# ffn1's weights held over both passes, and four smaller moves, in a macaron layer stack on one Trainium2 core

## The edit

1. `ffn1` and `attend_and_ffn1` become one stage, `ffn1_twice`. The weights w1, w2, b1, b2 lie in a scope around both passes and are loaded once, in the first prepare. In attend SP's four loads and VectorE's four halvings are gone.
2. In `experts` VectorE's step begins with the output of slot t-4, in both kinds of stage.
3. In `prepare` the rows are normalised by ScalarE: x * rstd + shift, as an activation with a scale and a bias for each row. GpSimd computes shift = -mean * rstd with two more small operations. ScalarE's step is normalise(g), copy(g-1), keep(g-2). VectorE keeps the additions and the statistics, and waits for the rstd of group g-2 before statistics(g).
4. `store` is gone. The last experts program has the additions behind VectorE's loop and the output DMAs behind SP's loads of the outputs, with no block boundary between.

```diff
@@ prepare
-            for g in range(NG + 1):
-                if g < NG:
-                    statistics(g)
-                if g:
-                    normalise(g - 1)
+            for g in range(NG):
+                dve.wait_ge(rstd_ready.sem, rstd_ready.at(g - 1))
+                statistics(g)
...
+                nc.gpsimd.tensor_scalar(shift[:, r, :], mv[:, r, :, 0], -1.0, None, ALU.mult).then_inc(pool_own.sem, 1)
+                pool.wait_ge(pool_own.sem, pool_own.at(3 * g + 2))
+                nc.gpsimd.tensor_tensor(rstd[:, r, :], rstd[:, r, :], k.minus_half[:, 0:GRP], ALU.pow).then_inc(pool_own.sem, 1)
+                pool.wait_ge(pool_own.sem, pool_own.at(3 * g + 3))
+                nc.gpsimd.tensor_tensor(shift[:, r, :], shift[:, r, :], rstd[:, r, :], ALU.mult).then_inc(rstd_ready.sem, 1)
...
+            def normalise(g):
+                r = g % 2
+                act.wait_ge(rstd_ready.sem, rstd_ready.at(g + 1))
+                for j in range(GRP):
+                    t = g * GRP + j
+                    ins = nc.scalar.activation(xn[:, t, :], x[:, t * D:(t + 1) * D], ACT.Identity,
+                                               scale=rstd[:, r, j:j + 1], bias=shift[:, r, j:j + 1])
+                ins.then_inc(xn_ready.sem, 1)
...
-            for g in range(NG + 1):
+            for g in range(NG + 2):
                 if g < NG:
-                    copy(g)
-                if g and nr:
-                    keep(g - 1)
+                    normalise(g)
+                if 0 <= g - 1 < NG:
+                    copy(g - 1)
+                if g >= 2 and nr:
+                    keep(g - 2)
@@ experts
             if not by_token:
                 bring_back(k, sp, top)
+            if out is not None:
+                store_groups(k, sp, out)
...
                 if top == 1:
+                    if at(4):
+                        output(*at(4))
                     if at(0):
                         weights(*at(0), expert(0))
                     if at(2):
                         gated(*at(2))
+                else:
                     if at(4):
-                        output(*at(4))
-                else:
+                        output_biased(*at(4), expert(4))
                     if at(1):
                         bias(*at(1), expert(1))
                     if at(2):
                         silu(*at(2), expert(2))
-                    if at(4):
-                        output_biased(*at(4), expert(4))
             rounds(dve, slots, LEADS, RING, step, reader(mybir.EngineType.DVE))
+            if out is not None:
+                for g in range(NG):
+                    take_back(k, dve, g, top)
@@ attend
-                wait(sp, added, GRP)
-                for dst, src in expert_loads:
-                    sp.dma_start(dst, src, allow_slow_non_contiguous=True).then_inc(expert_in.sem, 16)
...
-                    if n == SCALE2:
-                        wait(dve, expert_in, len(expert_loads))
-                        for e in range(1, NE, 2):
-
-                            V.tensor_scalar(k.w2[:, e], k.w2[:, e], 0.5, None, ALU.mult).then_inc(scaled.sem, 1)
@@ store becomes store_groups, called by experts
+    for g in range(NG):
+        sp.wait_ge(k.added.sem, k.added.at(g + 1))
+        sp.dma_start(by_group[:, g], k.x[:, g * GRP * D:(g + 1) * GRP * D].rearrange("p (j d) -> p j d", j=GRP)
+                     ).then_inc(k.out_stored.sem, 16)
+    sp.wait_ge(k.out_stored.sem, k.out_stored.at(NG))
@@ stages
+def ffn1_twice(k, w, out):
+
+    with ExitStack() as outer:
+        prepare(k, k.wg1[:, :], NE, ffn1_weights(k, k.scope(outer), w), True)
+        with ExitStack() as stack:
+            ffn1_passes(k, k.scope(stack), True, True)
+        attend(k, w)
+        with ExitStack() as stack:
+            ffn1_passes(k, k.scope(stack), False, False, out)
```

More of the change, by code:

```diff
@@ L13 @@
 ds = bass.ds
-STAGES = ("ffn0", "mamba", "ffn0", "ffn1", "attn and ffn1")
+STAGES = ("ffn0", "mamba", "ffn0", "ffn1, attn, ffn1")
 P = 128
@@ L763, in shared, with experts @@
     close_places(k, NG, 1)
-def experts(k, top, slots, early=0, by_token=False):
+def experts(k, top, slots, early=0, by_token=False, out=None):
     nc = k.nc
@@ L986, in experts, with attend @@
     k.pending = top
-def attend(k, w, expert_loads):
+    if out is not None:
+        k.out_stored.close(NG)
+def attend(k, w):
     nc = k.nc
@@ L1061, in attend @@
         END = 4 * NG + 9
-        SCALE2 = 20
         def group_behind(when, n):
@@ L1427, in attend, with mamba @@
             s.close(2 * GRP)
-def mamba(k, w):
+def mamba(k, w, out):
     nc = k.nc
@@ L2165, in _, with store_groups @@
             do(V.memset(k.carry[:, :].rearrange("p (e t) -> p e t", e=NE)[:, :, 0:1], 0.0))
-def store(k, out):
-    nc = k.nc
-    top = k.pending
-    out_stored = k.counter("output_stored", 16)
+def store_groups(k, sp, out):
     by_group = out.rearrange("b t d -> (b t) d").rearrange("(g j p) d -> p g j d", p=P, j=GRP)
-    k.start()
-    with nc.Block() as block:
-        @block.vector
-        def _(dve):
-            for g in range(NG):
-                take_back(k, dve, g, top)
-        @block.sync
-        def _(sp):
-            for g in range(NG):
-                sp.wait_ge(k.added.sem, k.added.at(g + 1))
-                sp.dma_start(by_group[:, g], k.x[:, g * GRP * D:(g + 1) * GRP * D].rearrange("p (j d) -> p j d", j=GRP)
-                             ).then_inc(out_stored.sem, 16)
-            sp.wait_ge(out_stored.sem, out_stored.at(NG))
+    for g in range(NG):
[3 more added lines that the diff above has]
+    sp.wait_ge(k.out_stored.sem, k.out_stored.at(NG))
 EARLY = 16
@@ L2199, in macaron, with ffn0 @@
         for stage in STAGES:
-            {"ffn0": ffn0, "ffn1": ffn1, "attn and ffn1": attend_and_ffn1, "mamba": mamba}[stage](k, w)
-        store(k, out)
-def ffn0(k, w):
+            {"ffn0": ffn0, "ffn1, attn, ffn1": ffn1_twice, "mamba": mamba}[stage](k, w, out)
+def ffn0(k, w, out):
     with ExitStack() as stack:
@@ L2235, in ffn1_weights, with ffn1_passes @@
     ]
-def ffn1_passes(k, S, by_token, scale):
+def ffn1_passes(k, S, by_token, scale, out=None):
     nc = k.nc
@@ L2257, in ffn1_passes @@
     route(k, SLOTS2)
-    experts(k, 2, SLOTS2, by_token=by_token)
-def ffn1(k, w):
-    with ExitStack() as stack:
-        S = k.scope(stack)
-        prepare(k, k.wg1[:, :], NE, ffn1_weights(k, S, w), True)
-        ffn1_passes(k, S, True, True)
-def attend_and_ffn1(k, w):
-    with ExitStack() as stack:
-        S = k.scope(stack)
-        attend(k, w, ffn1_weights(k, S, w))
-        ffn1_passes(k, S, False, False)
+    experts(k, 2, SLOTS2, by_token=by_token, out=out)
+def ffn1_twice(k, w, out):
[6 more added lines that the diff above has]
+            ffn1_passes(k, k.scope(stack), False, False, out)
 _INS = ['L0_attn_x', 'L0_attn_router_w', 'L0_attn_in_w', 'L0_attn_conv_w', 'L0_attn_conv_b', 'L0_attn_dt_bias',
```

24 lines of the change are left out of this document (6 added, 18 removed).

## What the kernel has to compute

```
x = x + 0.5 * ffn0(norm(x))    # shared geglu + top-1 of 8 geglu experts, 128 -> 512 -> 128
x = x + mamba(norm(x))         # 4 state-space experts, softmax-weighted sum
x = x + 0.5 * ffn0(norm(x))
x = x + 0.5 * ffn1(norm(x))    # top-2 of 8 experts, gelu (even) or silu (odd), biases b1, b2
x = x + attn(norm(x))          # causal attention, q and k of width 16
x = x + 0.5 * ffn1(norm(x))    # the same weights as before
```

## The kernel as it stood

| | us |
|---|---|
| median of 3 runs | 1892.19 |
| lowest, highest | 1887.52, 1894.34 |
| profiled execution, its own time | 1893.43 |
| its span, first to last instruction | 1891.6 |
| mamba with its prepare | about 251 to 966 of the span |
| ffn0 expert programs | 110 to 250, 1085 to 1199 |
| prepare of ffn1, its routing | 1199 to 1234, 1234 to 1279 |
| ffn1 experts, first pass | 1280 to 1445 |
| attend | 1445 to 1626 |
| ffn1 routing and experts, second pass | 1626 to 1860 |
| last additions and stores | 1861 to 1891.6 |

### One profiled run, no edit

One profiled execution on the slowest core, in us unless ns is written; L12 is line 12 of the kernel. 1 busy time (PEld: TensorE's weight loads), 2 busy tenths in 40 slices (PEclk: granted clock), 3 DMA queues, 4 the chain that ended last, 5 costly groups with the idle time before them and its releaser, 6 DMA issues. The chain is left out here.

```text
span 1891.6 us, 35848 instructions
## 1 busy us (share of the span) xinstructions
PE 1548.9 (82%) x9952; PEld 1284.0 (68%) x10015; DVE 1239.6 (66%) x2814; ACT 929.5 (49%) x1898; POOL 1052.9 (56%) x1376
## 2 busy tenths in 40 slices
PE   5879965799999999999779799638994679469882
PEld 3559962578888888888745599627984367358772
DVE  4535557689999998998555355684564567654545
ACT  2213314687787878787522133125662466245541
POOL 2135731388888888888820347335443562267772
PEclk9999966899999999999979999658997788679996
DMA  7001130000000000000050011602221240011114
GB/s 239 1 23 33 44 101 29 2 2 3 2 3 3 3 3 3 3 3 3 1 190 6 23 31 46 201 1 58 61 60 39 67 112 28 12 32 50 50 49 151
DMA packets 72407, 83.61 MB, mean 44 GB/s; under 512 B 27936, under 2 KB 44608, under 8 KB 72272
## 3 DMA queue, kind: packets, MB, share of 16 engines
q1 hardware_dynamic: 58288, 53.56, 9.2%
q0 software_dynamic: 13856, 28.40, 5.6%
q10 hardware_dynamic: 128, 0.02, 0.0%
HBM read 54.94 MB, written 24.90 MB: 42 GB/s over the span
## 5 line engine op out<-in xcount | busy, mean ns | idle before, releaser
L811 POOL DMA_INDIRECT rows_in<-xn_rows,slot_token x188 | 197.4, 1050 | 116.5 <-PE ps L842 64.9
L866 PE MATMUL ps<-w,inner_slot 128*128 x1760 | 238.7, 279 | 10.4 <-DVE y L957 9.0
L854 PE MATMUL ps<-gT,w_slot 128*128 128x128 f32 x1760 | 245.1, 283 | 2.2 <-ACT gT L888 2.1
L854 PEld LDWEIGHTS ps<-gT,w_slot 128*128 128x128 f32 x1760 | 219.8, 196 | 13.2 <-issue 5.2
L866 PEld LDWEIGHTS ps<-w,inner_slot 128*128 128x128 f32 x1760 | 213.6, 192 | 21.2 <-issue 19.5
L817 POOL DMA_INDIRECT y_rows<-y,slot_row x149 | 146.2, 981 | 116.6 <-DVE y L951 90.4
L934 DVE TENSOR_TENSOR hb<-ps,b 128x512 f32<-128x512 f32 x142 | 98.3, 692 | 134.8 <-PE ps L854 134.5
L1830 DVE SCALAR_TENSOR_TENSOR xbc<-ps,cw,xbc 128x1021 f32<-128x1021 f32 x132 | 168.3, 1275 | 18.2 <-ACT xbc L1709 16.1
L1584 PE MATMUL ps<-xnT,win 128*128 128x512 f32 x256 | 136.1, 658 | 25.8 <-DVE xbc L1830 20.0
L2012 POOL TENSOR_TENSOR xd<-t,xd 128x256 f32<-128x256 f32 x128 | 94.9, 741 | 87.3 <-DVE t L1865 87.3
L486 POOL TENSOR_TENSOR oh_slot<-match,tile_of 128x284 bf16<-128x284 bf16 (+1 forms) x48 | 46.6, 971 | 169.4 <-DVE match L467 169.4
(11 more groups left out here) (294 smaller groups left out, 3937.7 us busy)
## 6 DMA issues: line engine op xcount, KB each, us to landing
w<-in_L_ffn_W SPq DMA_DIRECT2D x6, 2048.0 KB, 10.7
xn_rows<-xn SPq DMA_DIRECT2D x24, 256.0 KB, 4.0
xn<-y_rows SPq DMA_DIRECT2D x24, 256.0 KB, 5.1
y_rows<-y SPq DMA_DIRECT2D x71, 64.0 KB, 1.5
rows_in<-xn_rows,slot_token POOLq DMA_INDIRECT x220, 2.7
y_rows<-y,slot_row POOLq DMA_INDIRECT x149, 2.3
right<-rows SPq DMA_DIRECT2D x128, 3.0 KB
xn_rows<-rows SPq DMA_DIRECT2D x8, 256.0 KB, 2.0
```

The lines of the kernel that those rows point to most:

```text
L811: nc.gpsimd.indirect_dma_start(k.rows_in[:, q, :], None, k.xn_rows[:, :], bass.IndirectOffsetOnAxis(ap=k.slot_token[:, s:s + 1], axis=0)). ...
L854: ins = nc.tensor.matmul(h1[:, u, b * P:(b + 1) * P], w[:, b * P:(b + 1) * P], k.gT[:, r, :], start=True, stop=True)
L866: ins = nc.tensor.matmul(py[:, q % 2, :], k.inner_slot[:, q % RING, b * P:(b + 1) * P], w_dn[:, ds(e * (FB * D) + b * D, D)], start=(b == ...
```

## A guess before measuring

Bounds: TensorE in ffn0's expert program, VectorE in prepare, GpSimd in ffn1's second pass. Terms 3.4 + 7.6 + 0.9 + 5.1 + 5.3 = 22.3 us off 1893.43 gave 1871.1, predicted as 1870; 8 in 10: 1859 to 1881.

## Timing with the edit

The kernel now needs 1.4% less time.

The changed kernel takes 1864.19 us (median of 4 runs, 1861.64 to 1867.53); the kernel before, in the same comparison, 1893.26 (4 runs). The ratio is 0.9856, with a 95% interval of 0.9839 to 0.9872: 24 to 30 us faster. The prediction said 1870, within 1859 to 1881. The profiled execution has a span of 1864.5 us, 27.1 less than before.

The account below looks back on a forecast made before the run.

Parts of the forecast that it names:

- Prepare: Both prepares: normalisation moves from VectorE to ScalarE, TensorE becomes the limit at 2.55 us a group; -3.4 us together.
- Rival (c): Prepare: ScalarE becomes the bound, both prepares lose 1.2 us from the late start; 1876 us, chance 0.13.
- First pass: ffn1's first pass: with y first the down matmuls never wait for y; -7.6 us, bounds 0 and -18.
- what TensorE then waits for is silu: ffn1's first pass, odd experts' slots: a wait for silu of 0.3 to 0.7 us a round stays.
- Rivals (a) and (b): ffn1's first pass: the order only moves the stall, 1878 us, chance 0.17; or all gaps go, 1860 us, chance 0.08.
- Second pass: ffn1's second pass: bound by GpSimd, gains only in the drain, where scatters wait for late y; -0.9 us.
- runs 4 steps away from y: 0: ffn1's second pass: GpSimd works 4 steps from y, so y first gains 0 except in the drain.
- ffn0: ffn0's expert programs: TensorE has no gap to fill, so y first gains and loses nothing; 0.
- Rival (d): ffn0's expert programs: VectorE's later copy meets GpSimd's scatter and GpSimd becomes the bound; slower, up to 1924 us, chance 0.04.
- Weights kept: Attend: without the second weight load a late gather comes 4.15 us sooner, halving gives 1.0; -5.1 us, bounds -2 and -6.
- of the 1.47 us of halving I count 1.0: Attend: removing VectorE's halving of weights saves 1.0 us, as VectorE stands in the chain from scores to exponential.
- Last additions: End of kernel: additions no longer wait behind a boundary for SP to issue all 16 loads; -5.3 us, bounds -3 and -5.5.

Follow-up runs that it names:

- numbers 1 to 4: Four kernels, each with one part of the change (weights kept, ffn1's order, prepare's normalisation, last additions) put into the kernel before: 0.9963, 0.9931, 0.9980, 0.9981.
- norm_alone: The kernel before with only the rows of the two prepares normalised by ScalarE: 0.9980 of the kernel before.
- number 12: Changed kernel with one VectorE register load a round in ffn1's expert programs and ScalarE's round beginning at gelu or tanh of slot t-2: 1859.78 us, 0.9835 of before.
- the order alone: The kernel before with only VectorE's y put first in ffn1's expert programs: 0.9931 of the kernel before.
- end_alone: The kernel before with only the last additions and stores moved inside the last expert program: 0.9981 of the kernel before.

## Looking back

### Why the prediction came out, step by step

- **Which stage each part acts in, and that the parts add up**: right, by the stages of numbers 1 to 4.
- **Prepare**: -3.4 forecast for both, -3.9 measured in the changed kernel and -3.8 in norm_alone. TensorE became the bound. Its groups stand 2.45 us apart (2.55 forecast). Rival (c) is out: ScalarE waits for TensorE, 0.26 us a group in five of the eight and longer in the last two, as TensorE's transposes and ScalarE's copy of the logits show in the changed kernel:

```profile
1219.78 0.90 PEld L211 LDWEIGHTS ps<-ident,xn 128*128 128x128 f32 x4
...
1220.17 0.18 ACT L246 COPY logits<-ps 128x32 f32<-128x32 f32 x1 [0.26 <-PE ps L219]
...
1222.23 0.90 PEld L211 LDWEIGHTS ps<-ident,xn 128*128 128x128 f32 x4
...
1222.62 0.18 ACT L246 COPY logits<-ps 128x32 f32<-128x32 f32 x1 [0.26 <-PE ps L219]
```

  By the rule of the Trainium skill (ScalarE: Activation LUTs, Rules for kernel authors) that add and mul belong on VectorE the edit would have lost time (the prediction worked it out to 4.5 us a prepare); the runs show a gain. The rule prices the operation and not the engine that has room; here 1.65 us on ScalarE were cheaper than 1.09 on VectorE.
- **First pass**: -7.6 forecast, -9.1 measured (-8.5 alone). The slot came out at 142.0 / 70 = 2.03 us against 2.05. The gain itself came as argued: the down matmuls' wait for y went, and 12.9 us of idle time became 1.5. Wrong was what was to remain: the step "what TensorE then waits for is silu" failed. The remainder, 5.9 of the 7.4 us, stood before the up matmuls, which waited for ScalarE's copy of the turned rows. The prediction had that copy late too, in an even expert's slots, by a late bias; the root was the head of ScalarE's own round, shown by number 12. VectorE's loads accounted for about 1 us of the rest. That a remainder reckoned from another wait (0.6 us a round) came near the one measured (7.4 / 17 = 0.44) is luck. Rivals (a) and (b) are out: the stall didn't move over in full, and it didn't vanish.
- **Second pass**: -0.9 forecast within 0 to -1.5; -1.8 measured, -2.8 with the order alone. The term was too small, by other executions of the same order too: first turning to last scatter takes 185.6 to 186.8 us in the five with y last and 183.1 to 184.5 in the four with y first, 2.5 us less by the means. The drain came as argued: GpSimd's two waits of 0.73 and 0.81 us for late y near the end are gone. The step that failed is that GpSimd "runs 4 steps away from y: 0": it doesn't at the start of the pass, where its first scatter waits for the first y. That scatter started 11.0 to 11.4 us after the first turning and now starts after 9.1 to 9.5, 1.8 us sooner.
- **ffn0**: 0 forecast, 0 measured. Rival (d)'s mechanism is there at d = 0.20 us, the price on the path is 0: GpSimd stands idle 43 us, and its scatters grew by 7.5. The prediction charged d to the path, and here it went to the engine's slack. The Trainium skill (SBUF — State Buffer, Who interferes with whom) calls the shared port an exclusive lock; the exchange of 1208 against 983 ns and of 974 against 1172 ns, by moving one copy, agrees with it.
- **Weights kept**: -5.1 forecast; 4.4 for the load, as means over fourteen executions (-4.15 forecast), none that shows for the halving (-1.0 forecast). The step that failed is "of the 1.47 us of halving I count 1.0": VectorE had room for it there, busy 12.67 of 16.60 us with the halving (norm_alone). The second stretch of attend, 89.7 us before and 87.6 after, took 84.3 to 86.3 us in the twelve other executions, with the edit and without, so that difference is not the change's; it goes with the granted clock, as the last section shows.
- **Last additions**: -5.3 forecast; -4.6 in the changed kernel, -5.4 in end_alone, and -5.1 by the means of the nine executions with this part and the five without (26.9 against 32.0 us). The first addition starts 2.9 us after the load's issue, as forecast. "VectorE never waits again" was wrong by 0.63 us, before the second group:

```profile
1839.23 0.43 SPq L280 DMA_DIRECT2D xnT<-y_rows  x1
...
1842.15 1.14 DVE L300 SCALAR_TENSOR_TENSOR x<-xn,gate,x 128x128 f32<-128x128 f32 x4 [6.38 <-DMA xnT<-y_rows]
...
1845.10 1.14 DVE L300 SCALAR_TENSOR_TENSOR x<-xn,gate,x 128x128 f32<-128x128 f32 x4 [0.63 <-DMA xnT<-y_rows]
```

- **The sum.** By the means of the executions with a part and without it, the stages that changed give 3.9 + 9.2 + 4.4 + 2.5 + 5.1 = 25.1 us against 22.3 forecast. The ratio of 0.9856 is 27.3 us, with 24 as its lower end, so the 2.2 that no stage shows lie within the noise: mamba and the ffn0 after it, from the last logits to the next return, took 910.3 to 919.6 us in the eight kernels whose code is the same there. That the total came within 5 us is in part luck: 1.0 us too much for the halving stands against terms that were too small, the first pass by 1.6 and the second by 1.6.

The fastest kernel here is one_load_head_moved, 1859.78 us (0.9835). Its interval overlaps that of the changed kernel (0.9839 to 0.9872); what is shown is its first pass, 5.5 us shorter.

### What to carry to other kernels

In a loop whose bound engine waits on helpers, put first in each helper's step the operation whose inputs have long been ready, and let a round begin at such an operation: the register load and the branch at the round's head then lie in slack; here they held up the bound engine when they stood in front of an operation on the path. When a wait is removed, find the next one by times, over all the stalls of a kind (what ended the same short time before each of them), and check in the code what it waits for, since the profile can name an engine that only happened to finish then. And before a stage's difference between two profiles is given to an edit, look at the granted clock in that stage and at another execution of the same code.

### What was not expected of the hardware

- A 4.5 MB load on SP's queue and indirect gathers of 64 KB that run beside it: VectorE waited 4.6 to 6.5 us at one and the same gather in the six executions with the load, against 0.4 to 2.3 in the eight without. Why the gather comes later is not shown.
- A register load of four words takes 0.34 us on VectorE and 0.31 on ScalarE, of eight words 0.60 us.
- The granted clock of a stage with pauses differs between executions of the same code. In attend, between the second and the third copy of logits, it was 0.78 to 1.00 of the 2.4 GHz, a mixture of both levels, and with 0.78 the stretch took 18.6 us in place of 16.6. TensorE is busy 12 to 14 of 16.6 us there. Clearer still is the stretch from the fourth to the fifth copy, whose code is the same in all fourteen executions: 12.0 us at 1.00 in eight of them, 13.6 at 0.93 or 0.94 in four, and 15.3 at 0.84 in two, which are the profiles of before and after. From 400 to 900 us, in mamba, where it is busy 491 to 496 of 500 us, the clock was 1.00 in all fourteen.
